# Causal attention inside a two-layer block on one Trainium2 core: sums in every step, turnings by column tiles, an earlier first half, packed narrow maxima

## The chip, the core and the metric

The kernel runs on one NeuronCore of a Trainium2 chip. The metric is the device time of one launch in microseconds (us); lower is better. The engines are TensorE (PE; PEld is its weight loader), VectorE (DVE), ScalarE (ACT), GpSimd (POOL) and SyncE (SP), whose queue issues DMAs.

## What is computed

Two layers over x of shape (2, 2048, 256). Only the attention of the second layer is touched by the change:

```python
def _L0_ffn_ref(x, ln1_w, ln2_w, wqkv, wo, gate_w, w13, w2):
    h = _rmsnorm(x, ln1_w)
    qkv = jnp.einsum('bsh,oh->bso', h, wqkv)          # 16 query heads, 4 key/value heads, 16 wide
    ...
    q = _apply_rope(q, cos, sin); k = _apply_rope(k, cos, sin)
    scores = jnp.einsum('bqhd,bkhd->bhqk', q, k) * scale
    scores = jnp.where(causal[None, None], scores, jnp.finfo(scores.dtype).min)
    probs = jax.nn.softmax(scores, axis=-1)
    attn = jnp.einsum('bhqk,bkhd->bqhd', probs, v).reshape(B, S, NH * HD)
    x = x + jnp.einsum('bso,ho->bsh', attn, wo)
    ...                                               # then a mixture of 8 experts, 2 a token
```

## The kernel before

`stage6` holds this attention. It starts at about 264 us of the span and its last sums are done shortly before 1170 us; stages 1 to 4 (the first layer) come ahead of it, `stage7` and `stage8` (routing, experts) behind it.

**Groups, chunks, steps.** The 2 batches times 4 key heads make 8 groups of 4 query heads. A group's 2048 queries are 4 chunks of 512. A step is one chunk against one key tile of 128, so a group has 4 + 8 + 12 + 16 = 40 steps, and there are 320. On the diagonal only the last 512, 384, 256 or 128 columns count. The table `STEPS` numbers them; a group begins at a multiple of 40, its chunks at 0, 4, 12 and 24 behind it.

**One step.** `pair(n, ...)` makes the scores of two heads on PE, in four column tiles of 32 (`tile_position=(0, at)`), with a mask of 128 columns added on the diagonal (L1602). ACT takes the exponentials (L1715) out of three score banks `pS` into `prob`, a ring of 4 steps. `values(n)` adds the step's weighted sums of all four heads into one bank `pO`, in float32, one head per column tile (L1617). PE is in order. In loop pass n it issues: maxima, scores of step n+1 for heads 0 and 1, maxima, *sums*, maxima, scores for heads 2 and 3, maxima, and `chunk_out` where one is due. The five places for maxima are called `some(0)` to `some(4)`.

**When the sums run.** In an even pass the sums of two steps, in an odd one none:

```python
while summed < n and (n % 2 == 0 or plan.last_unit_step < n < plan.wide or n >= last_step - 1):
    values(summed)
    summed += 1
```

Every chunk starts at an even step. So at a chunk's start n, pass n ends the old chunk (sums of n-2 and n-1), pass n+1 has no sums, and the first sums of the new chunk, which overwrite `pO`, come in pass n+2.

**Maxima ahead of time.** Softmax subtracts the row maximum in the score product itself, so every query row's maximum must be known first. "Units" do this: PE forms query by key scores of one head, one query tile and up to 512 keys in a bank of `pM` (L1565), and DVE reduces it: L1772 for a full unit, L1768 with the causal mask added for the last part of a row, which is 128, 256, 384 or 512 wide. Four `pM` banks go round; PE waits for the bank's last reader. `background()` lists the units in order, `schedule()` spreads them over the steps by `cost()`; chunks 0 and 1 of group 0 and ten units of chunk 2 come ahead of step 0 (`plan.before`). A chunk's maxima are negated and split in three bf16 parts (POOL), turned once on PE (L1555, item "M"), copied by ACT (L1679) and put into `QT` by SP (L1397).

**The chunk's end.** DVE, behind all units of pass n, copies `pO` to `oS` (L1788). PE turns `oS` in `chunk_out` at the end of pass n+1 (L1626, four 128 by 128 turnings), and DVE divides and stores (L1795, L1797). `values` of a chunk's first step waits for the copy (`s.o_out`).

**Before step 0.** PE turns and projects 16 pairs of token tiles (L1524, L1534); DVE and POOL rotate them. DVE then splits group 0's keys and queries in three bf16 parts (L1350 to L1354: keys, heads 0 and 1, heads 2 and 3), all 16 tiles of a batch at once, and SP turns each by a DMA transpose into `KT` (L1378) and `QT` (L1386, one a head). PE meanwhile projects pairs 8 to 13; pairs 14 and 15 stand between the first units (`plan.front`).

Of the kernel before, what the change touches and what calls it, by code (L numbers as in the profile page):

```python
# [22 lines left out]
BF16 = mybir.dt.bfloat16  # L23
# [7 lines left out]
P = 128  # L31
# [1114 lines left out]
BANKS = 4  # L1146
NSC = 3
# [14 lines left out]
def background():  # L1162

    items = []
    for gi in range(NG):
        for c in range(CH):
            items += [("U", gi, h, qt, part) for h in range(GRP) for qt in range(4 * c, 4 * c + 4) for part in range(c + 1)]
# [12 lines left out]
def cost(item):  # L1180
    return unit_width(item[3], item[4]) + 110 if item[0] == "U" else 300
# [49 lines left out]
class Plan:  # L1231


    def __init__(self):
# [4 lines left out]
        self.front = pairs[:PAIRS_AHEAD] + [x for n, unit in enumerate(units)  # L1239
                                            for x in (pairs[PAIRS_AHEAD + n // 4:PAIRS_AHEAD + n // 4 + 1] if n % 4 == 3 else []) + [unit]]  # L1240
# [25 lines left out]
def stage6(nc, sb, ps, sem, env, base_env):  # L1266
# [7 lines left out]
    with ExitStack() as ctx:  # L1274
# [33 lines left out]
        pMb = [pM[:, k, :].bitcast(BF16) for k in range(BANKS)]  # L1308
# [3 lines left out]
                 "vv_init", "mpad", "norm1", "qchain", "mchain", "first_chain", "first_copied")  # L1312
# [7 lines left out]
        mrow_in = [sem(f"c_mrow_in{n}") for n in range(2)]  # L1320
        keys_in = sem("c_keys_in")
# [34 lines left out]
        def split_queries(ns, ch, copied, t0, g, h0, h1, room):  # L1356
            at = g * GRP * HD
            q = QKV[:, t0:t0 + TB, at + h0 * HD:at + h1 * HD].rearrange("p t (h d) -> p t h d", d=HD)
            split(ns, ch, copied, q, lambda n: Qt[:, h0:h1, :, n * HD:(n + 1) * HD].rearrange("p h t d -> p t h d"), PARTS_Q,
                  [r[:, :, h0 * HD:h1 * HD].rearrange("p t (h d) -> p t h d", d=HD) for r in room])  # L1360

        with nc.Block() as block:
            @block.sync
            def _(sp):
# [4 lines left out]
                def turned_in(gi):  # L1369
                    if gi >= 2:  # L1370
                        sp.wait_ge(s.pv, NS_ * (gi - 1))
                    if gi:
                        sp.wait_ge(s.qchain, 10 * (gi - 1) + 5)
                        sp.wait_ge(s.kparts, 6 * (gi - 1) + 3)
                    else:
                        sp.wait_ge(s.tile_pad, 3)
                        sp.wait_ge(f.first_ready, 1)
                    sp.dma_start_transpose(KT[:, gi % 2, :].rearrange("p (t n) -> p t n", n=P),  # L1378
                                           Kt[:, :, :].rearrange("p t n -> p (t n)")).then_inc(keys_in, 16)
                    if gi:  # L1380
                        sp.wait_ge(s.qchain, 10 * gi)
                        sp.wait_ge(s.kparts, 6 * gi)
                    for h in range(GRP):
                        if gi == 0:
                            sp.wait_ge(f.first_ready, 2 + h // 2)
# [3 lines left out]
                turned_in(0)  # L1389
# [15 lines left out]
            def _(pool):  # L1405
# [44 lines left out]
                pool.wait_ge(f.turned_pool, NPOOL)  # L1450
                mch = Chain(pool, s.mchain)

                def prepare(gi):
                    t0, g = gi // NKV * TB, gi % NKV
                    pool.wait_ge(keys_in, 16 * gi)
# [62 lines left out]
            def _(pe):  # L1518
# [7 lines left out]

                def project(i):
                    pe.wait_ge(f.xT_out, i + 1)
                    for j in range(2):
                        t = 2 * i + j  # L1530
                        if t >= NSC:
                            pe.wait_ge(f.qkv_out, t - NSC + 1)
                        for c in range(C):
                            last = nc.tensor.matmul(pS[:, t % NSC, 0:QKVW], xT[:, i % 2, j, c, :], wqkvT[:, c, :],  # L1534
                                                    start=(c == 0), stop=(c == C - 1))
                        last.then_inc(f.qkv_mm, 1)

                def projected_pair(i):
                    if i + 1 < NP:
                        turn(i + 1)  # L1540
                    project(i)

# [6 lines left out]
                def beside(item):  # L1549
                    kind = item[0]  # L1550
                    bank = take(item)
                    if kind == "M":
                        k = item[1]
                        pe.wait_ge(s.mparts, k + 1)
                        nc.tensor.transpose(pMb[bank][:, 0:P], mpart[:, k % CH, :, :].rearrange("p t n -> p (t n)"),  # L1555
                                            identb[:, :]).then_inc(s.m_mm, 1)
                        return
                    _, gi, h, qt, part = item
                    par = gi % 2
                    if qt == 0:  # L1560
                        pe.wait_ge(keys_in, 16 * gi + 16)
                        pe.wait_ge(queries_in[h], 16 * gi + 16)
                    w = unit_width(qt, part)
                    for at in QUARTERS:
                        last = nc.tensor.matmul(pM[at:at + 32, bank, 0:w], QT[0:ROWS, par, h, qt * P + at:qt * P + at + 32],  # L1565
                                                KT[0:ROWS, par, 512 * part:512 * part + w], start=True, stop=True,
                                                tile_position=(0, at))
# [65 lines left out]
                for item in plan.front:  # L1633
                    if item[0] == "P":
                        projected_pair(item[1])
                    else:
# [6 lines left out]
                summed = 0  # L1643
                for n in range(len(STEPS)):
# [945 lines left out]
```

## Time and profile before

| | |
|---|---|
| time, median of 3 runs | 1695.01 us (1689.81 to 1696.64) |
| the profiled execution | 1690.36 us, its span 1688.6 us |
| PE / DVE / ACT / POOL busy in the span | 1585.4 / 1167.7 / 924.3 / 559.7 us |
| PE, DVE, ACT busy in 304 to 342 us (before step 0) | 30.36, 28.84, 7.60 of 38 us, granted clock 0.79 |
| PE, DVE, ACT busy in 360 to 450 us (group 0) | 85.86, 84.99, 58.98 of 90 us, granted clock 1.00 |

Rows of the trace give the start in us of the span, the time busy, engine, line, operation and how many (x4), and in brackets the idle time before and who ended it. PE's matmuls are pipelined: a row's busy time includes the way through the array, so the true pace is the distance from one start to the next. Four matmuls on four column tiles start within 15 ns of each other and are called a set here. A float32 set of the sums has two records per matmul.

### The profile page before, as it was taken

The page shows a single profiled execution, that of the slowest core. Times are in us where ns is not written, and L with a number is a line of the kernel's source. Part 1 is how long each engine was busy: PE and PEld are TensorE (multiplying, and loading weights), DVE is VectorE, ACT ScalarE, POOL GpSimd, SP SyncE. Part 2 cuts the span into 40 slices and gives each one's busy share as a digit, 9 for nine tenths or more (in the row PEclk, how much of TensorE's full clock was granted, in tenths as well). Part 3 has the DMA queues.
Part 4 walks back from the last instruction along what each step waited for, and adds up shares of the span by engine and source line. Part 5 has one row for each costly group of instructions (what it writes and reads, how often), then busy time and mean ns, then how long its engine had stood idle before and what let it go on. Part 6 is the DMA issues. An engine that isn't in the chain of part 4 may idle for free. (4 is left out here: it accounts for less than half of the span.)

```text
span 1688.6 us, 47816 instructions
## 1 busy us (share of the span) xinstructions
PE 1585.4 (94%) x18160; PEld 833.0 (49%) x18160; DVE 1167.7 (69%) x3195; ACT 924.3 (55%) x2069; POOL 559.7 (33%) x843
## 2 busy tenths in 40 slices
PE   7899997899999999999999999999984999999996
PEld 3367664433444444444444444434873555555554
DVE  5732688799999898988989899861783433444342
ACT  6034553246777677776777777778662333333331
POOL 2541237253614203021030300000475344454443
PEclk9999998889999999999999999999995999999999
DMA  5000000304040120403004030000477777777774
GB/s 168 1 7 20 1 2 7 63 2 65 3 65 3 28 40 3 65 4 50 18 3 65 4 65 3 3 3 30 143 257 240 126 129 131 130 127 131 128 128 68
DMA packets 253418, 106.94 MB, mean 63 GB/s; under 512 B 209600, under 2 KB 249032, under 8 KB 253192
## 3 DMA queue, kind: packets, MB, share of 16 engines
q1 hardware_dynamic: 234448, 80.62, 23.1%
q0 software_dynamic: 13392, 18.49, 6.4%
q10 hardware_dynamic: 5352, 4.76, 0.8%
q8 instruction: 148, 2.42, 0.6%
q14 instruction: 78, 0.64, 0.1%
HBM read 30.88 MB, written 23.67 MB: 32 GB/s over the span
## 5 line engine op out<-in xcount | busy, mean ns | idle before, releaser
L1715 ACT ACTIVATE prob<-pS 128x512 f32<-128x512 f32 (+1 forms) x1244 | 572.5, 551 | 232.4 <-PE pS L1602 155.3
L1772 DVE TENSOR_REDUCE mx<-pM 128x1 f32<-128x512 f32 x768 | 501.6, 685 | 50.1 <-PE pM L1565 46.8
L1565 PE MATMUL pM<-KT,QT 96*32 96x512 bf16 (+3 forms) x5120 | 444.0, 355 | 16.4 <-DVE mx L1772 5.6
L1597 PE MATMUL pS<-QT,KT 99*32 99x512 bf16 (+3 forms) x4976 | 421.8, 352 | 3.4 <-DMA QT<-mrow 1.6
L2478 PE MATMUL bank<-w13T,QKV 128*128 x568 | 256.9, 596 | 16.6 <-ACT QKV L2505 16.6
L1617 PE MATMUL pO<-prob,VV 128*32 128x512 f32 (+3 forms) x2560 | 261.9, 528 | 0.0
L1768 DVE CUSTOM_DVE_ANT_0 junk<-pM,mask_row 128x128 bf16<-128x128 f32 (+3 forms) x512 | 240.0, 483 | 29.8 <-PE pM L1565 29.4
L1597 PEld LDWEIGHTS pS<-QT,KT 99*32 99x32 bf16 x4976 | 130.7, 95 | 195.1 <-ACT prob L1715 123.2
L1491 POOL CAST mpart<-mneg 128x16 bf16<-128x16 f32 x32 | 6.3, 198 | 621.1 <-DVE mneg L1780 621.1
L2538 DVE TENSOR_TENSOR QKV<-QKV,bank 128x512 f32<-128x512 f32 x71 | 48.8, 687 | 232.7 <-issue 200.9
L1565 PEld LDWEIGHTS pM<-KT,QT 96*32 96x32 bf16 x5120 | 135.2, 96 | 140.7 <-DVE mx L1772 49.3
L2459 POOL DMA_INDIRECT out_dram<-QKV x71 | 111.6, 1572 | 197.1 <-ACT QKV L2520 137.8
L2478 PEld LDWEIGHTS bank<-w13T,QKV 128*128 128x128 f32 x568 | 108.6, 191 | 124.4 <-issue 120.9
L2520 ACT ACTIVATE QKV<-bank,QKV 128x256 f32<-128x256 f32 x71 | 33.7, 474 | 207.6 <-DMA out_dram<-QKV 147.4
L2489 PE MATMUL bank<-w2T,QKV 128*128 x568 | 134.4, 379 | 2.4 <-DVE QKV L2552 2.4
L2489 PEld LDWEIGHTS bank<-w2T,QKV 128*128 128x128 f32 x568 | 107.8, 190 | 47.2 <-issue 36.2
L1617 PEld LDWEIGHTS pO<-prob,VV 128*32 128x32 f32 x2560 | 74.1, 109 | 108.3 <-issue 56.5
L1602 PE MATMUL pS<-mask_kq,identb 128*32 128x128 bf16 x2004 | 114.4, 221 | 0.0
L2447 POOL COPY QKV<-QKV 128x512 uint16<-128x512 uint16 x71 | 82.6, 1164 | 17.4 <-issue 10.0
L1948 POOL DMA_INDIRECT queue<-QKV x64 | 67.3, 1051 | 20.9 <-issue 17.4
L1602 PEld LDWEIGHTS pS<-mask_kq,identb 128*32 128x32 bf16 x2004 | 53.8, 97 | 28.0 <-issue 2.2
L2505 ACT COPY QKV<-QKV 128x512 uint16<-128x512 uint16 x71 | 53.5, 754 | 19.3 <-DMA QKV<-QKV 19.3
(362 smaller groups left out, 1968.4 us busy)
## 6 DMA issues: line engine op xcount, KB each, us to landing
raw<-in_ffn_w_dram SPq DMA_DIRECT2D x48, 256.0 KB
QKV<-queue SPq DMA_DIRECT2D x71, 136.0 KB, 2.6
out_dram<-x ACTq DMA_DIRECT2D x8, 512.0 KB
x<-_attn_hidden_states_dram SPq DMA_DIRECT2D x14, 256.0 KB, 5.5
QKV<-QKV SPq DMA_TRANSPOSE x142, 3.2
QT<-mrow SPq DMA_DIRECT2D x128, 3.0 KB
out_dram<-QKV POOLq DMA_INDIRECT x71, 3.9
wc_s<-in_attn_Wc_dram SPq DMA_DIRECT2D x1, 1024.0 KB, 8.3
```

The source lines that it names most:

```text
L1565: last = nc.tensor.matmul(pM[at:at + 32, bank, 0:w], QT[0:ROWS, par, h, qt * P + at:qt * P + at + 32], KT[0:ROWS, par, 512 * part:512 * pa ...
L1597: last = nc.tensor.matmul(into[at:at + 32, lo:512], KT[0:ROWS + 3, par, kt * P + at:kt * P + at + 32], QT[0:ROWS + 3, par, h, 512 * c + lo ...
L1602: last = nc.tensor.matmul(into[at:at + 32, lo:lo + P], identb[:, at:at + 32], mask_kq[:, :], start=False, stop=True, tile_position=(0, at))
L1617: last = nc.tensor.matmul(pO[32 * h:32 * h + 32, lo:512], VV[:, gi % 2, kt, :], prob[:, n % RING, h, lo:512], start=(kt == 0), stop=(kt == ...
L1715: nc.scalar.activation(prob[:, n % RING, h, lo:512], scores_at(p)[:, lo:512], ACT.Exp, scale=SCALE).then_inc(s.head_exp, 1)
L1768: nc.vector.tensor_tensor_reduce(junk[:, plan.count[item] % 2, 0:w], pM[:, plan.bank[item], 0:w], mask_row[:, 512 - w:512], 1.0, -3e38, AL ...
L1772: nc.vector.reduce_max(mx[:, h, qt, part:part + 1], pM[:, plan.bank[item], 0:w], AX.X).then_inc(s.unit_max, 1)
L1948: nc.gpsimd.indirect_dma_start(out=v.queue[:, :], out_offset=bass.IndirectOffsetOnAxis(ap=slots[:, t, a:a + 1], axis=0), in_=QKV[:, t, 0:R ...
L2447: nc.gpsimd.tensor_copy(xp[:, j % 2, :].rearrange("p (a n) -> p a n", a=2), apart(xq[:, j % R, 0:H], C)).then_inc(s.x_parts, 1)
L2459: nc.gpsimd.indirect_dma_start(out=v.out_rows[:, :], out_offset=bass.IndirectOffsetOnAxis(ap=tail[:, j % RT, E:E + 1], axis=0), in_=y[:, j ...
L2478: last = nc.tensor.matmul(pH[:, j % 2, a, :], xqT[:, j % 2, c * P:(c + 1) * P], w13T[:, c, bass.ds(e * (2 * FFN) + a * FFN, FFN)], start=( ...
L2489: last = nc.tensor.matmul(pY[:, j % 2, 0:H], gT[:, j % 2, f * P:(f + 1) * P], w2T[:, f, bass.ds(e * H, H)], start=(f == 0), stop=(f == FC ...
```

## The change

1. `values(n - 1)` runs in every pass n: the sums of one step each time.
2. Both turnings in the loop go by column tiles. "M" is 4 matmuls of 32 columns on 4 tiles instead of one 128 by 128 turning; `chunk_out` is 16 float32 matmuls against `ident` instead of 4 turnings.
3. Group 0's keys and queries are split and turned in two halves: tiles 0 to 7 on DVE, tiles 8 to 15 on POOL, behind its rotations, with DMA transposes of half the width. SP issues five transposes for the first half, then five for the second, and only then the puts of maxima.
4. In group 0 (`PACKED = 1`) the last part of a row that is 128 wide is formed for four heads in one bank, and that of 256 for two; PE adds the mask by one more set, and DVE reduces all heads in one plain L1772-like instruction.
5. Pairs 14 and 15 are no longer done as two blocks between the first units; their turning ("X") and their four projections ("T") stand singly between units 4, 8, 14, 20 and 26.

```diff
+            if gi < PACKED:
+                for h in range(GRP):
+                    items += [("U", gi, (h,), qt, part) for qt in range(4 * c, 4 * c + 4) for part in range(c + 1)
+                              if part < c or qt % 4 >= 2]
+                    if h % 2:
+                        items.append(("U", gi, (h - 1, h), 4 * c + 1, c))
+                items.append(("U", gi, tuple(range(GRP)), 4 * c, c))
...
+        single = {4: ("X", NP - 1), 8: ("T", T - 4), 14: ("T", T - 3), 20: ("T", T - 2), 26: ("T", T - 1)}
...
+                sp.wait_ge(s.tile_pad, 3)
+                turned_first(SOON, (f.first_ready, 1), [(f.first_ready, 2 + h // 2) for h in range(GRP)], keys_first, queries_first)
+                sp.wait_ge(s.late_chain, 5)
+                turned_first(LATER, (s.late_copied, 3), [(s.late_chain, 10)] + [(s.late_copied, 6)] * (GRP - 1), keys_in, queries_in)
...
+                late = Chain(pool, s.late_chain)
+                split_first_keys(nc.gpsimd, late, s.late_copied, LATER)
+                split_queries(nc.gpsimd, late, s.late_copied, 0, 0, 0, GRP, [rem[:, r] for r in range(2)], LATER)
...
-                        nc.tensor.transpose(pMb[bank][:, 0:P], mpart[:, k % CH, :, :].rearrange("p t n -> p (t n)"),
-                                            identb[:, :]).then_inc(s.m_mm, 1)
+                        for j, at in enumerate(QUARTERS):
+                            last = nc.tensor.matmul(pM[at:at + 32, bank, 0:P], mpart[:, k % CH, j, :], identb[:, :], start=True,
+                                                    stop=True, tile_position=(0, at))
...
+                    if packed:
+                        squares = pM[:, bank, 0:len(heads) * w].rearrange("p (h n) -> p h n", n=w)[:, :, w - P:w]
+                        for at in QUARTERS:
+                            last = nc.tensor.matmul(squares[at:at + 32], mask_kq[:, at:at + 32],
+                                                    identb[:, :].unsqueeze(1).to_broadcast([P, len(heads), P]),
+                                                    start=False, stop=True, tile_position=(0, at))
...
-                        last = nc.tensor.transpose(pM[:, bank, j * P:(j + 1) * P], oS[:, j * P:(j + 1) * P], ident[:, :])
+                        for at in QUARTERS:
+                            last = nc.tensor.matmul(pM[at:at + 32, bank, j * P:(j + 1) * P], oS[:, j * P + at:j * P + at + 32],
+                                                    ident[:, :], start=True, stop=True, tile_position=(0, at))
...
-                    while summed < n and (n % 2 == 0 or plan.last_unit_step < n < plan.wide or n >= last_step - 1):
-                        values(summed)
-                        summed += 1
+                    if n:
+                        values(n - 1)
...
+                    if n > 1:
+                        nc.vector.tensor_reduce(mx[:, h:h + n, qt, part], pM[:, plan.bank[item], 0:n * w].rearrange("p (h n) -> p h n", n=w),
+                                                AX.X, ALU.max).then_inc(s.unit_max, 1)
```

PE's order around a chunk's start shows where the sums go. This is PE before, from pass 132 of the loop (the end of a second chunk) to the turning of `oS` in pass 133; `pO<-prob,VV` are sums, `pM<-KT,QT` units, `pS` scores and masks:

```order
L1617 MATMUL pO<-prob,VV 32x512 x4
L1617 MATMUL pO<-prob,VV 32x128 x4
L1565 MATMUL pM<-KT,QT 32x512 x4
L1597 MATMUL pS<-QT,KT 32x512 x4
L1565 MATMUL pM<-KT,QT 32x512 x4
L1597 MATMUL pS<-QT,KT 32x512 x8
L1602 MATMUL pS<-mask_kq,identb 32x128 x4
L1565 MATMUL pM<-KT,QT 32x256 x4
L1597 MATMUL pS<-QT,KT 32x512 x4
L1602 MATMUL pS<-mask_kq,identb 32x128 x4
L1565 MATMUL pM<-KT,QT 32x512 x8
```

And PE of the change at the same place, from the old chunk's last sums to just behind the new chunk's first:

```order
L1664 MATMUL pO<-prob,VV 32x128 x4
L1605 MATMUL pM<-KT,QT 32x512 x4
L1644 MATMUL pS<-QT,KT 32x512 x4
L1605 MATMUL pM<-KT,QT 32x512 x4
L1644 MATMUL pS<-QT,KT 32x512 x8
L1649 MATMUL pS<-mask_kq,identb 32x128 x4
L1605 MATMUL pM<-KT,QT 32x256 x4
L1644 MATMUL pS<-QT,KT 32x512 x4
L1649 MATMUL pS<-mask_kq,identb 32x128 x4
L1605 MATMUL pM<-KT,QT 32x512 x4
L1664 MATMUL pO<-prob,VV 32x512 x4
L1605 MATMUL pM<-KT,QT 32x512 x4
```

The 512 wide sums ahead have gone one pass up, and the new chunk's first sums now stand in pass 133, between its two units of 512, one pass earlier than before.

PE ahead of step 0, before, from the projection of pair 13 on:

```order
L1534 MATMUL pS<-wqkvT,prob 128x384 x4
L1565 MATMUL pM<-KT,QT 32x128 x4
L1565 MATMUL pM<-KT,QT 32x256 x4
L1565 MATMUL pM<-KT,QT 32x384 x4
L1524 MATMUL pO<-ident,x 128x128 x4
L1534 MATMUL pS<-wqkvT,prob 128x384 x4
L1565 MATMUL pM<-KT,QT 32x512 x4
```

And in the change:

```order
L1561 MATMUL pS<-wqkvT,prob 128x384 x4
L1605 MATMUL pM<-KT,QT 32x384 x4
L1605 MATMUL pM<-KT,QT 32x512 x4
L1605 MATMUL pM<-KT,QT 32x384 x4
L1605 MATMUL pM<-KT,QT 32x512 x4
L1552 MATMUL pO<-ident,x 128x128 x4
L1605 MATMUL pM<-KT,QT 32x256 x8
L1612 MATMUL pM<-identb,mask_kq 32x2x128 x4
L1605 MATMUL pM<-KT,QT 32x384 x4
```

Four units of two heads now stand ahead of the first piece of projection work, which is a turning alone, and the 256 wide parts of two heads share a bank with one mask set.

## Rows read from the trace of the kernel before

**Rows 1.** Windows: busy us (and count) of each engine, clock, DMA share, GB/s

```profile
674.67:777.17 102.50, 101.61 (x1888) 43.93 (x1876) 92.33 (x241) 73.16 (x166) 18.51 (x37) 1.00 0.18 29
1150.00:1170.00 20.00, 18.55 (x304) 7.19 (x296) 0.69 (x1) 18.01 (x42) 0.00 (x0) 1.00 0.01 2
```

**Rows 2.** Groups by form on PE, 674.67 to 777.17 us: busy us, mean ns

```profile
L1565 PE MATMUL pM<-KT,QT 96*32 96x512 bf16 x452 | 43.6, 381 | 0.5 <-DVE mx L1772 0.2
L1597 PE MATMUL pS<-QT,KT 99*32 99x512 bf16 x448 | 41.8, 383 | 0.1
L1617 PE MATMUL pO<-prob,VV 128*32 128x512 f32 x224 | 27.3, 592 | 0.0
```

**Rows 3.** The same view of DVE: the last part of a row, 128 wide

```profile
L1768 DVE CUSTOM_DVE_ANT_0 junk<-pM,mask_row 128x128 bf16<-128x128 f32 x16 | 4.5, 282 | 0.0
```

**Rows 4.** Waits, same stretch: us in total, times, longest

```profile
ACT prob L1715 <- PE pS L1602: 19.8, 16, 2.2
PEld pS L1597 <- ACT prob L1715: 16.2, 57, 0.4
...
PEld pM L1565 <- DVE mx L1772: 4.1, 14, 0.5
```

**Rows 5.** Timeline around one pair of sums, 603 to 606 us

```profile
603.57 1.89 PE L1617 MATMUL pO<-prob,VV 128*32 128x512 f32 x16
...
605.29 0.39 PE L1565 MATMUL pM<-KT,QT 96*32 96x512 bf16 x4
...
605.95 0.60 ACT L1715 ACTIVATE prob<-pS 128x512 f32<-128x512 f32 x1 [1.61 <-PE pS L1597]
```

**Rows 6.** Timeline at a chunk's start (step 132), 700 to 706 us

```profile
700.69 1.25 PE L1617 MATMUL pO<-prob,VV 128*32 128x512 f32 x16
...
701.76 0.39 PE L1565 MATMUL pM<-KT,QT 96*32 96x512 bf16 x4
...
703.36 0.61 PE L1565 MATMUL pM<-KT,QT 96*32 96x512 bf16 x8
703.41 0.68 DVE L1788 COPY oS<-pO 128x512 f32<-128x512 f32 x1
...
704.67 0.66 PE L1626 MATMUL pM<-ident,oS 128*128 128x128 f32 x4
705.26 0.40 PE L1597 MATMUL pS<-QT,KT 99*32 99x512 bf16 x4
```

**Rows 7.** Timeline at a group's start (step 120), 674 to 675 us

```profile
674.59 0.39 PE L1565 MATMUL pM<-KT,QT 96*32 96x512 bf16 x4
674.67 0.68 DVE L1788 COPY oS<-pO 128x512 f32<-128x512 f32 x1
```

**Rows 8.** Timeline around one turning of maxima, 477 to 479 us

```profile
477.67 0.39 PE L1597 MATMUL pS<-QT,KT 99*32 99x512 bf16 x4
477.99 0.23 PE L1555 MATMUL pM<-identb,mpart 128*128 128x128 bf16 x1
478.15 0.40 PE L1597 MATMUL pS<-QT,KT 99*32 99x512 bf16 x4
```

**Rows 9.** Timeline of POOL and DVE rotating at once, 289 to 291 us, and DVE alone

```profile
289.93 1.11 POOL L1337 TENSOR_TENSOR bys_pool<-QKV,sinb 128x320 f32<-128x320 f32 x1
...
290.24 1.15 DVE L1337 TENSOR_TENSOR prob<-QKV,sinb 128x320 f32<-128x320 f32 x1
...
302.53 0.48 DVE L1337 TENSOR_TENSOR prob<-QKV,sinb 128x320 f32<-128x320 f32 x1
```

**Rows 10.** Timeline ahead of step 0: transposes, first units, step 0's scores

```profile
310.68 10.70 SPq L1386 DMA_TRANSPOSE QT<-Qt  x4
...
315.21 0.51 PE L1565 MATMUL pM<-KT,QT 96*32 96x128 bf16 x12 [4.00 <-DMA QT<-Qt]
...
320.96 0.69 DVE L1768 CUSTOM_DVE_ANT_0 junk<-pM,mask_row 128x512 bf16<-128x512 f32 x1 [4.34 <-PE pM L1565]
...
348.82 0.62 PE L1597 MATMUL pS<-QT,KT 99*32 99x512 bf16 x4
```

More of the change, by code:

```diff
@@ L1146 @@
 BANKS = 4
+PACKED = 1
 NSC = 3
@@ L1180, in cost @@
 def cost(item):
[L1181 removed]
+    return len(item[2]) * unit_width(item[3], item[4]) + 110 if item[0] == "U" else 300
 def schedule():
@@ L1238, in __init__ @@
         pairs = [("P", i) for i in range(NP // 2, NP)]
-        self.front = pairs[:PAIRS_AHEAD] + [x for n, unit in enumerate(units)
-                                            for x in (pairs[PAIRS_AHEAD + n // 4:PAIRS_AHEAD + n // 4 + 1] if n % 4 == 3 else []) + [unit]]
+        single = {4: ("X", NP - 1), 8: ("T", T - 4), 14: ("T", T - 3), 20: ("T", T - 2), 26: ("T", T - 1)}
+        self.front = pairs[:PAIRS_AHEAD] + [x for n, unit in enumerate(units) for x in ([single[n]] if n in single else []) + [unit]]
         for s in range(len(STEPS)):
@@ L1320, in stage6 @@
         mrow_in = [sem(f"c_mrow_in{n}") for n in range(2)]
+        keys_first = sem("c_keys_first")
+        queries_first = [sem(f"c_queries_first{h}") for h in range(GRP)]
         keys_in = sem("c_keys_in")
@@ L1541, in projected_pair @@
                     project(i)
+                waited = set()
                 def take(item):
@@ L1557, in beside @@
+                        last.then_inc(s.m_mm, 1)
                         return
-                    _, gi, h, qt, part = item
+                    _, gi, heads, qt, part = item
                     par = gi % 2
[L1560 to L1567, printed above, removed]
+                    stage = (gi, qt >= TB // 2) if gi == 0 else (gi, True)
@@ new lines, in beside @@
+                    keys, queries = (keys_in, queries_in) if stage[1] else (keys_first, queries_first)
+                    for h in heads:
+                        if stage + (h,) not in waited:
+                            pe.wait_ge(keys, 16 * gi + 16)
+                            pe.wait_ge(queries[h], 16 * gi + 16)
+                            waited.add(stage + (h,))
+                    w, packed = unit_width(qt, part), len(heads) > 1
+                    for j, h in enumerate(heads):
+                        for at in QUARTERS:
+                            last = nc.tensor.matmul(pM[at:at + 32, bank, j * w:j * w + w],
+                                                    QT[0:ROWS, par, h, qt * P + at:qt * P + at + 32],
+                                                    KT[0:ROWS, par, 512 * part:512 * part + w], start=(j == 0), stop=not packed,
+                                                    tile_position=(0, at))
@@ L1746, in _ @@
                 first = Chain(dve, s.first_chain)
-                split(nc.vector, first, s.first_copied, QKV[:, 0:TB, NH * HD:(NH + 1) * HD],
-                      lambda n: Kt[:, :, n * HD:(n + 1) * HD], PARTS_K, [rem[:, r, :, 0:HD] for r in range(2)])
+                split_first_keys(nc.vector, first, s.first_copied, SOON)
                 dve.wait_ge(s.first_copied, 3)
@@ L1751, in _ @@
                 for half in range(2):
-                    split_queries(nc.vector, first, s.first_copied, 0, 0, 2 * half, 2 * half + 2, [rem[:, r] for r in range(2)])
+                    split_queries(nc.vector, first, s.first_copied, 0, 0, 2 * half, 2 * half + 2, [rem[:, r] for r in range(2)], SOON)
                     dve.wait_ge(s.first_copied, 6 + 3 * half)
```

85 lines of the change are left out of this document (52 added, 33 removed).

## The prediction

> **What bounds the kernel now.** I read the windows first, then PE's groups, the waits, and last the timeline at the places that the change touches. In one whole group, from one copy of `pO` to the next 40 steps on, 102.50 us pass; PE is busy 101.61 of them, DVE 92.33, ACT 73.16 [rows 1]. PE looks full, but a busy time holds the way through the array, so I count what PE needs by the pace of its sets. Two steps' sums take from 603.57 to 605.29 us, 1.72 us, and are eight passes of 512 columns [rows 5]: 0.215 us a pass, with a little issue 0.218 for a bf16 set of 512, and in proportion 0.165, 0.11 and 0.058 for 384, 256 and 128. A step's 512 wide sums cost 0.86.
>
> A group has (452 + 448) / 4 = 225 sets of 512 [rows 2], 49.1 us. The code gives 16 units and 16 score sets of each narrower width: 32 x (0.165 + 0.11 + 0.058) = 10.7 us. It gives 64 mask sets, 3.7 us. Sums are 28 steps of 512 (224 records of 8 a step, [rows 2]), 24.1 us, and four each of 384, 256 and 128, 5.1 us. A maxima turning: the score set at 477.67 should end its pace at 477.89, the turning starts at 477.99, the next set at 478.15 [rows 8], so 0.26 us. A turning of `oS` takes 0.59 to the next set [rows 6] and I add the same 0.10 at its start: 0.69. Four of each are 3.8 us. The sum is 96.5 us, so **PE stands still for about 6.0 us a group.** The waits say for whom: the score banks' weight loads wait for ACT 57 times, the units' for DVE 14 times, while ACT itself is starved for 19.8 us behind masks alone [rows 4]. Both come from the sums in pairs: for 1.72 us no scores and no units come. ACT's mean exponential is 73.16 / 160 = 0.46 us [rows 1]; it empties its three banks in 1.4 us and idles 1.61 us [rows 5]; then scores come faster than ACT takes them, and PE waits. I put 4 of the 6.0 to ACT and 2 to DVE, by their counts.
>
> **The change, part by part.**
>
> *Sums in every pass.* The same sums, in twice as many blocks. What does one more block cost? The set after the pair starts at 605.29, no later than 1.72 us of passes ask [rows 5], and a 512 and a 128 wide step take 700.69 to 701.76, 1.07 us = 0.86 + 0.21 [rows 6]. So nothing; upper bound 0.01 a block. The block shrinks to 0.86 us, less than the 1.4 us of work in ACT's three banks, and PE gives four scores in a pass of some 2.5 us, where ACT needs 1.8 to 2.2. The waits for ACT should nearly all go; of those for DVE about half, as DVE stays at 92 of some 100 us. Left: about 1.1 us a group. Gain 4.9; bounds 0 (the waits move elsewhere) and 6.0.
>
> *What that makes late.* The first sums of a chunk now come one pass earlier, before the pass's last maxima and scores, and they overwrite `pO`, which DVE copies behind all units of the pass before. Behind them stand, in order on PE, scores for heads 2 and 3 and the units, and behind those ACT and DVE. At step 132 the sums would stand between the two units at 703.36, that is at 703.58; the copy starts at 703.41 and lasts 0.68, to 704.09 [rows 6]: PE waits 0.5 and some 0.1 for the signal. At a group's start they would stand at 674.59, the copy ends at 675.35 [rows 7]: 0.76 + 0.1. Moved sums leave DVE a shorter block to catch up in, which adds up to one unit, 0.3 or so. I take 1.1 at a group's start, 0.9 and 0.6 at the next two chunks and 0.1 at the last, whose last passes are light: 2.7 us a group. Bounds: 0, and for a DVE with four full banks ahead of the copy: a unit is 92.33 / 160 = 0.58 us of DVE [rows 1], so 4 x 0.58 + 0.68, less the 1.0 us of a half pass that PE has to issue anyway, 2.0 at each of four starts, 8 us.
>
> *Turnings.* Maxima: a set of 128 at 0.058 and no gap, for 0.26: -0.20. `oS`: 4 x 4 float32 matmuls are four sets of the kind of the 128 wide sums, 0.21 each [rows 6]: 0.86 for 0.69, +0.17. Their weight loads are those of the sums and lie under the passes. Together -0.1 us a group: nothing. The gaps at a turning agree with the Trainium skill (TensorEngine Tiling, "Key Properties": changing the tiling mode drains the engine); that sums beside scores have none also agrees, both being 128 by 32 tiles. Against the turning speaks the Trainium skill, "TensorE: Matmul & The Clock Gate", "Terms", by which transpose mode is 4 times faster for float32: by it the four sets would take 4 x 0.43 = 1.7 us.
>
> So a middle group saves 4.9 - 2.7 + 0.1 = 2.3 us, and I take **2.0**, for the extra lag of DVE: six groups, 12 us. Group 7 has units in its first half only; in its end ACT is busy 18.01 of 20 us [rows 1] and sets the pace, so 2 us. Group 0 is as much DVE's as PE's; its packed maxima save DVE some 0.5 us a chunk (four parts of 128 take 4 x 0.28 [rows 3], one reduction of 512 about the 0.68 of the copy of the same width; the pairs of 256 give little) and cost PE 0.4 us of mask sets and more narrow passes. With part of the smoother sums: 2.5 us.
>
> *Ahead of step 0.* Before, the first transposes of queries are issued at 310.68, PE waits 4.00 us for them until 315.21, DVE then idles 4.34 us behind pair 14, and step 0 begins at 348.82 [rows 10]. Pair 15 stands between units in the same way; I estimate 6 us of idle DVE for both. From the first unit on DVE has 58 units to reduce until step 0 and sets the pace. The single projections can hide in its time: one is about a third of the block that cost 4.34, and four banks hold 4 x 0.58 = 2.3 us. PE is slow here, though (the granted clock falls to half, 1.2 GHz, after PE has waited). I count 3 of the 6 us as saved. Half the tiles halve the elements of DVE's split but keep its 24 instructions; I estimate it three quarters as long, some 3 us less. But POOL now splits at the same time. When both rotate, DVE's 0.48 us product takes 1.15, to just after POOL's ends [rows 9]. With 24 DVE instructions and 16 of POOL's side by side I expect 3 to 5 us of such waits: the split's gain is gone, and the half-width transposes give 1 to 1.5 us less on the way. The start of the units stays near 315. The Trainium skill ("SBUF — State Buffer") makes the shared port an exclusive lock held for a whole instruction; the 1.15 agrees, and by it copies and casts wait too. POOL's late half is done near 318 by my estimate. SP's second five transposes, each half of 10.70 / 4 [rows 10], take 6.7 us more, to 325, and the first put of maxima stands behind them; but chunk 0's maxima are not there much earlier, and the units of tile 8 on come more than 10 us later. Taken together: **3.5 us**, bounds 0 and 9.
>
> **The sum.** 12 + 2 + 2.5 + 3.5 = 20 us, from the profiled execution's 1690.4 us to 1670.4. Its time is 4.6 us under the median of the runs shown and near their lowest; the median might thus come out between 1670 and 1675, and I say 1672.
>
> **The rivals.**
>
> *The copy eats the gain.* DVE comes to most chunk starts with two or three banks full and PE waits 1.5 us, not 0.7: 6 us a group instead of 2.7. The loop then gains nothing; 3.5 + 2 remain: about 1688. For it: DVE at 92 of 102.5 us, 95% once the group is shorter. Against: at the two starts looked at, one of them a group's, the copy would end only 0.5 and 0.8 us behind the place of the sums [rows 6, 7].
>
> *Slower, by the same wait.* It decides from (4.9 + 0.1) / 4 = 1.25 us a start in the loop, and with what is won at both ends from 1.9 us. At the bound of 2.0 everywhere and a quarter more of PE's waits left: about 1698.
>
> *Slower turnings of `oS`.* If float32 through 32 column tiles cost 1.7 us a chunk, 31 x 1.0 = 31 us are lost: 1701. Against: the 128 wide sums, same width, kind and tiles, at 0.21 [rows 6].
>
> *All waits go.* PE never waits for ACT or DVE, the copy is in time as PE's wait lets DVE catch up, and the time ahead of step 0 shrinks by 9: 6.0 x 7 + 9, less 9 us that still go at starts, is 42 us: about 1648.
>
> *It doesn't do what it says:* ACT is starved by masks and narrow steps, not by the pairs. Then the copy's wait is all that is new: 1690 + 16 - 5, about 1701. Against: the 1.61 us right behind a pair [rows 5].
>
> **Chances and range.** Forecast with its neighbourhood (1660 to 1681) 0.60; all waits go (1640 to 1660) 0.14; the copy eats the gain (1681 to 1692) 0.17; the three slower ones together 0.09. A measurement of this kernel tells about 0.5% (8 us) from no change. Faster by more: the first two, and a third of the copy's case at its fast end, 0.79; within 0.5%: 0.14; slower: 0.07. The range leaves out half of the fastest case and the slow ones: 1653 to 1688.
>
> **What would show it.** Right: in a middle group about 100.5 us instead of 102.5; sums in blocks of 0.86 us; ACT's idle spells under 0.7 us; PE waits of 0.5 to 1.1 us for the copy of `pO` ahead of the first sums of a chunk, as a new row; four `oS` sets of 0.21; no gap at either turning; step 0 near 345. Wrong: waits for the copy above 1.5 us; sets of `oS` above 0.3; waits for ACT still there in the middle groups; a first unit later than 317, or maxima waiting on SP's queue.

## The result, and the profile after

The changed kernel takes 1681.44 us in the median (1680.93 to 1683.85), beside 1695.24 us of the kernel before on the same chip (1689.81 to 1696.64): a ratio of 0.9938, interval 0.9917 to 0.9958. It is faster, by 0.6% (the two medians alone would give 0.8%), where I had forecast 1.4% and 1672 us. The profiled execution took 1680.93 us, its span 1679.2 us; the profiled one of before had 1690.36 and 1688.6.

I first cut both spans at the same places: the first scores of step 0, and DVE's copies of `pO` of each group's last chunk. One group is then the time from one such copy to the next, as in [rows 1].

| stretch | before | after | forecast of the gain | gain |
|---|---|---|---|---|
| to step 0 | 348.8 | 346.1 | 3.5 | 2.7 |
| group 0 (to its last copy) | 120.8 | 114.7 | 2.5 | 6.1 |
| groups 1 to 6 | 614.3 | 612.0 | 12 | 2.3 |
| group 7 | 84.9 | 84.9 | 2 | 0 |
| behind it | 519.8 | 521.4 | 0 | -1.6 |

The last row moves between 516.5 and 522.7 us over all kernels of this study, whose code there is one and the same. Most of what is missing, 9.7 us, is in groups 1 to 6: a middle group's 102.5 us became 102.0, not 100.5. Group 7 lacks another 2; group 0 gave 3.6 more than forecast. Windows of the group that answers to the first of [rows 1], in the profile after (busy us and count of PE, PEld, DVE, ACT, POOL):

```profile
664.86:766.89 102.03, 98.74 (x2000) 52.99 (x2000) 91.94 (x242) 74.72 (x165) 18.43 (x37) 1.00 0.18 29
```

PE is busy for 2.9 us less (98.74 for 101.61), but the group is only 0.5 shorter, so PE is now seen idle for 3.3 us of it, not 0.9. Who is waited for, in the same stretch (us in total, times, longest), beside [rows 4]:

```profile
ACT prob L1770 <- PE pS L1649: 15.3, 19, 2.1
PEld pS L1644 <- ACT prob L1770: 12.0, 44, 0.5
...
PEld pO L1664 <- ACT prob L1770: 4.3, 4, 1.4
...
PE pO L1664 <- ACT prob L1770: 2.8, 3, 1.2
PEld pM L1605 <- DVE mx L1825: 2.4, 8, 0.3
PEld pM L1605 <- DVE mx L1829: 1.6, 6, 0.4
```

L1664 is the line of the sums. Their wait, four times a group, is new. It is put down to ACT, but ACT was done; the timeline at the group's start says what ended it:

```profile
664.36 0.66 ACT L1770 ACTIVATE prob<-pS 128x256 f32<-128x256 f32 x2
664.86 0.68 DVE L1845 COPY oS<-pO 128x512 f32<-128x512 f32 x1
665.46 0.68 DVE L1829 TENSOR_REDUCE mx<-pM 128x1 f32<-128x512 f32 x1
665.62 0.19 PEld L1664 LDWEIGHTS pO<-prob,VV 128*32 128x32 f32 x8 [1.35 <-ACT prob L1770]
665.65 1.06 PE L1664 MATMUL pO<-prob,VV 128*32 128x512 f32 x8 [1.15 <-ACT prob L1770]
...
666.97 0.69 DVE L1825 CUSTOM_DVE_ANT_0 junk<-pM,mask_row 128x512 bf16<-128x512 f32 x1 [0.83 <-PE pM L1605]
...
667.14 0.77 ACT L1770 ACTIVATE prob<-pS 128x256 f32<-128x256 f32 x2 [2.12 <-PE pS L1649]
```

ACT ends at 665.02, the copy at 665.54, the sums start at 665.65. The last two rows matter as well: behind the stall both DVE (0.83 us) and ACT (2.12 us) run dry, so neither uses the time.

To put numbers on it I took each distance between the starts of two successive sets of PE, less the pace of the first (0.217 us for 512 columns of bf16, and in proportion), and added up what is left, sorted by what the second set is; the turnings and their gaps are apart. Mean of groups 1 to 6, us a group:

| kernel | a group | waits at score and unit banks | first sums of a chunk |
|---|---|---|---|
| before | 102.5 | 6.3 | 0 |
| after | 102.0 | 2.2 | 3.7 |
| forecast | 100.5 | 1.1 | 2.7 |

Of the values at the banks 0.9 us (before) and 0.5 us (after) are distances too long by under 0.03 us each, which need not be waits. Split by bank, the waits at score banks (for ACT) fell from 4.0 to 1.8 us and those at unit banks (for DVE) from 2.4 to 0.4.

The two turnings themselves are as forecast. `oS`, in the profile after, and what runs dry behind it:

```profile
595.70 1.08 PE L1674 MATMUL pM<-ident,oS 128*32 128x128 f32 x32
...
596.57 0.43 PE L1644 MATMUL pS<-QT,KT 99*32 99x512 bf16 x4
...
596.84 0.26 DVE L1852 RECIPROCAL den<-pM 128x16 f32<-128x16 f32 x1 [0.37 <-PE pM L1674]
...
597.10 0.60 ACT L1770 ACTIVATE prob<-pS 128x512 f32<-128x512 f32 x1 [0.55 <-PE pS L1644]
```

It is 0.87 us to the next set with no gap ahead of it. Before it was 0.59 [rows 6] and a gap of 0.11, since a mask set of 0.055 starts ahead of the turning's 704.67 at

```profile
704.51 0.23 PE L1602 MATMUL pS<-mask_kq,identb 128*32 128x128 bf16 x4
```

DVE and ACT both wait behind the turning. The maxima:

```profile
673.79 0.39 PE L1644 MATMUL pS<-QT,KT 99*32 99x512 bf16 x4
673.79 0.11 PEld L1589 LDWEIGHTS pM<-identb,mpart 128*32 128x32 bf16 x4
674.01 0.23 PE L1589 MATMUL pM<-identb,mpart 128*32 128x128 bf16 x4
674.16 0.10 PEld L1644 LDWEIGHTS pS<-QT,KT 99*32 99x32 bf16 x4 [0.27 <-ACT prob L1770]
674.17 0.40 PE L1644 MATMUL pS<-QT,KT 99*32 99x512 bf16 x4
```

The gap ahead is gone (673.79 to 674.01 is the pace of 512 columns). But the next set starts 0.16 us on, as in [rows 8]: the turning would have let it start after 0.06, and now its weights wait for ACT. By the Trainium skill ("TensorEngine Tiling (Array Packing)", "Key Properties"), changing the tiling mode drains the engine. The gaps of some 0.1 us ahead of and behind a transpose [rows 8] agree, and so do the gaps ahead of both turnings, which are gone here.

### The profile page after: what moved, and what is told of

It reads as the page before. It is cut to its first block and busy times, and to the rows that moved or that the text cites. A ratio compares the mean times of both kernels' runs of the same rounds, so it can differ in the third digit from the quotient of the medians.

```text
span 1679.2 us, 49865 instructions
## 1 busy us (share of the span) xinstructions
PE 1565.5 (93%) x19200; PEld 905.1 (54%) x19200; DVE 1164.2 (69%) x3143; ACT 934.3 (56%) x2069; POOL 571.0 (34%) x859
## 5 line engine op out<-in xcount | busy, mean ns | idle before, releaser
L1770 ACT ACTIVATE prob<-pS 128x512 f32<-128x512 f32 (+1 forms) x1244 | 583.7, 545 | 213.5 <-PE pS L1649 119.3
L1605 PE MATMUL pM<-KT,QT 96*32 96x512 bf16 (+3 forms) x5120 | 464.6, 352 | 8.1 <-DMA QT<-Qt 5.0
L1664 PE MATMUL pO<-prob,VV 128*32 128x512 f32 (+3 forms) x2560 | 293.3, 528 | 22.0 <-ACT prob L1770 21.1
L1825 DVE CUSTOM_DVE_ANT_0 junk<-pM,mask_row 128x128 bf16<-128x128 f32 (+1 forms) x480 | 229.5, 493 | 23.8 <-PE pM L1605 22.5
L1644 PEld LDWEIGHTS pS<-QT,KT 99*32 99x32 bf16 x4976 | 144.9, 96 | 166.8 <-ACT prob L1770 94.5
L1605 PEld LDWEIGHTS pM<-KT,QT 96*32 96x32 bf16 x5120 | 150.4, 97 | 144.4 <-issue 44.3
L2577 ACT ACTIVATE QKV<-bank,QKV 128x256 f32<-128x256 f32 x71 | 33.6, 473 | 208.0 <-DMA out_dram<-QKV 126.8
L1649 PE MATMUL pS<-mask_kq,identb 128*32 128x128 bf16 x2004 | 121.7, 220 | 0.0
L1664 PEld LDWEIGHTS pO<-prob,VV 128*32 128x32 f32 x2560 | 77.7, 110 | 66.8 <-ACT prob L1770 33.4
L2504 POOL COPY QKV<-QKV 128x512 uint16<-128x512 uint16 x71 | 83.8, 1180 | 17.7 <-issue 10.4
L1649 PEld LDWEIGHTS pS<-mask_kq,identb 128*32 128x32 bf16 x2004 | 61.7, 97 | 30.1 <-issue 3.9
```

Source lines behind the costliest of these rows:

```text
L1605: last = nc.tensor.matmul(pM[at:at + 32, bank, j * w:j * w + w], QT[0:ROWS, par, h, qt * P + at:qt * P + at + 32], KT[0:ROWS, par, 512 * p ...
L1644: last = nc.tensor.matmul(into[at:at + 32, lo:512], KT[0:ROWS + 3, par, kt * P + at:kt * P + at + 32], QT[0:ROWS + 3, par, h, 512 * c + lo ...
L1649: last = nc.tensor.matmul(into[at:at + 32, lo:lo + P], identb[:, at:at + 32], mask_kq[:, :], start=False, stop=True, tile_position=(0, at))
L1664: last = nc.tensor.matmul(pO[32 * h:32 * h + 32, lo:512], VV[:, gi % 2, kt, :], prob[:, n % RING, h, lo:512], start=(kt == 0), stop=(kt == ...
L1770: nc.scalar.activation(prob[:, n % RING, h, lo:512], scores_at(p)[:, lo:512], ACT.Exp, scale=SCALE).then_inc(s.head_exp, 1)
L1825: nc.vector.tensor_tensor_reduce(junk[:, plan.count[item] % 2, 0:w], pM[:, plan.bank[item], 0:w], mask_row[:, 512 - w:512], 1.0, -3e38, AL ...
```

## The experiments

Theory A: the trade was mis-sized. Sums in every pass free nearly the forecast time at the banks, the wait for the copy of `pO` takes most of it back, and the turnings cost what `oS` adds while what the maxima save is covered. Against it: B, turnings and the narrow sets hide a larger gain of the sums; C, the wait for the copy is time that PE would lose at the banks anyway; D, both turnings count with PE's own time; E, the form of the maxima's turning is to blame. All kernels below compute the whole output. Stretches are from their profiles, cut as above; "a group" is the common length of groups 1 to 5, of which the sixth falls short by up to 0.9 us. "banks" and "first sums" are worked out as in the table above, us a group. Each ratio is to the kernel before on the same chip.

| kernel | step 0 | group 0 | groups 1 to 6 | a group | banks | first sums | ratio |
|---|---|---|---|---|---|---|---|
| before | 348.8 | 120.8 | 614.3 | 102.5 | 6.3 | 0 | 1 |
| after | 346.1 | 114.7 | 612.0 | 102.0 | 2.2 | 3.7 | 0.9938 |
| e1, before + sums | 353.1 | 116.6 | 608.6 | 101.5 | 1.7 | 3.5 | 0.9936 |
| e2, after, pairs | 342.9 | 118.5 | 618.4 | 103.1 | 6.8 | 0 | 1.0000 |
| e3, first sums late | 348.8 | 115.9 | 597.7 | 99.6 | 2.8 | 0.7 | 0.9842 |
| e4, copy mid | 346.2 | 113.7 | 594.3 | 99.1 | 2.7 | 0.3 | 0.9815 |
| e12, copy at 4/5 | 346.7 | 115.3 | 601.5 | 100.2 | 2.3 | 1.9 | 0.9870 |
| e5, before + `oS` | 352.6 | 123.9 | 619.0 | 103.3 | 6.2 | 0 | 1.0034 |
| e6, before + maxima | 351.9 | 123.4 | 613.4 | 102.3 | 6.8 | 0 | 0.9993 |
| e7, e4 + `oS` turned as before | 349.2 | 114.2 | 590.1 | 98.4 | 2.7 | 0.3 | 0.9786 |
| e8, e4 + e3 | 346.6 | 115.4 | 600.8 | 100.2 | 4.1 | 0 | 0.9862 |
| e9, e7 unpacked | 345.9 | 115.3 | 589.8 | 98.3 | 2.7 | 0.3 | 0.9794 |
| e10, e7, pairs in front | 349.4 | 114.6 | 589.9 | 98.3 | 2.7 | 0.3 | 0.9796 |
| e11, e7, copy on ACT | 346.6 | 111.7 | 592.9 | 98.8 | 3.2 | 0 | 0.9810 |

**e1_sums_only and e2_pairs_back**, one part alone and the same part undone:

```
-                    while summed < n and (n % 2 == 0 or plan.last_unit_step < n < plan.wide or n >= last_step - 1):
-                        values(summed)
-                        summed += 1
+                    if n:
+                        values(n - 1)
```

> The kernel before with the sums of every pass in that pass, and nothing else of the change. Theory A (the trade was mis-sized): in a middle group the waits at the banks fall by some 4 us and the first sums of a chunk wait some 3.7 us for the copy of pO, as in the changed kernel; groups of 102.0 us, step 0 where it was, group 0 shorter by 2 to 4 us, group 7 longer by 1. Together 4 to 6 us less than before, ratio 0.997. Theory B (the turnings and the narrow sets hide a gain of the sums): more than 10 us less, ratio 0.994 or below. If the sums of every pass bring nothing at all, 1.000.

> The changed kernel with the sums in pairs of steps again. Theory A: middle groups of 102.5 us as before, PE's waits at score and unit banks back at about 5 us a group, no wait of sums for the copy; the 2.7 us ahead of step 0 and some 2.5 us of group 0 stay. 5 to 6 us less than before, ratio 0.9967, so 4 us above the changed kernel. Theory B (all gain is in the sums): ratio 1.000.

Measured: e1 0.9936 (0.9915 to 0.9956), e2 1.0000 (0.9987 to 1.0014). The middle group of e1, and of e2:

```profile
672.70:774.10 101.40, 98.39 (x1876) 47.75 (x1876) 91.73 (x241) 74.64 (x165) 18.43 (x37) 1.00 0.18 29
```

```profile
667.70:770.80 103.10, 102.08 (x2012) 46.64 (x2000) 92.29 (x241) 73.13 (x165) 18.49 (x37) 1.00 0.18 29
```

The sums alone give 1.0 us a middle group (102.5 to 101.5), and the rest of the change takes 0.5 to 0.6 of it back (101.5 to 102.0, 102.5 to 103.1). Both ratios are the ones that theory B had named (0.994 or below, and 1.000), and not A's 0.997 and 0.9967. I had expected a middle group of 102.0 in e1 and 102.5 in e2. So B is right in part: the rest of the change does hide a part of what the sums gain. A is right in kind: the waits at the banks fall and the wait for the copy comes, in e1 alone too. From step 0 to the last copy e1 gains 10.4 us, after 8.4, and e2 loses 2.7. By the times, the sums are all of the measured gain. At the banks they free 4.6 us a group (6.3 to 1.7), at the copy 3.5 are lost: 1.1, which is the 1.0.

**e3_first_sums_late, e4_copy_mid and e12_copy_four_fifths**, the same wait met from PE's side and, in two sizes, from DVE's. e3:

```
+                    first = n > 1 and STEPS[n - 1][2] == 0
-                    if n:
+                    if n and not first:
                         values(n - 1)
...
+                    if first:
+                        values(n - 1)
```

e4 (e12 has 4 for 3):

```
-                    for x in plan.beside[n]:
-                        beside(x)
+                    extra = plan.beside[n]
+                    for x in extra[:3 * len(extra) // 5]:
+                        beside(x)
                     if n and kt == 0:
                         chunk(CH * gi + c - 1, n)
+                    for x in extra[3 * len(extra) // 5:]:
+                        beside(x)
```

> The changed kernel, but the first sums of each chunk (which wait for the copy of pO) stand behind the second score pair of their pass, not ahead of it: half a pass, some 1.0 us, later. Theory A (the wait for the copy, 0.92 us at a start, is a loss of its own): it goes nearly whole, a middle group falls from 102.0 to 98.5 to 99.5 us, the kernel to about 1664 us, ratio 0.982. Theory C (the wait is time in which DVE catches up and PE would wait for it anyway, at the unit banks): PE's waits for DVE and ACT grow by as much, a group stays at 101.5 to 102.0, 1678 to 1681 us, ratio 0.993.

> The changed kernel, but DVE copies pO after three fifths of the units of the pass, not behind all of them: one or two units of 0.58 us earlier. Theory A: the wait of the first sums falls from 0.92 to 0.2 to 0.4 us a start, a middle group from 102.0 to about 99.5 to 100, the kernel to about 1668, ratio 0.985; the units behind the copy come later by its 0.68 us and cost at most 0.3 us a start. Theory C: the wait moves to the unit banks, a group of 101.5 to 102, ratio 0.993.

> The changed kernel with the copy of pO after four fifths of the units of its pass: one unit earlier at three of a group's four starts, none at the fourth. If the wait of the first sums follows DVE's place in its queue, it falls by one unit (0.6 us) a start: 3.7 to about 2.0 us a group, a group of 100.3 to 100.8 between 102.0 and 99.05, ratio 0.988. If DVE were idle there and only pv or the semaphore held the copy: 102.0, ratio 0.9938.

Measured: 0.9842 (0.9822 to 0.9862), 0.9815 (0.9795 to 0.9836) and 0.9870 (0.9842 to 0.9898). C falls: the wait for the copy was a loss of its own. (A had named 0.982, 0.985 and 0.988: e3 gave a little less, e4 more.) With the copy ahead of two units the group's start reads, in e4,

```profile
658.03 0.68 DVE L1845 COPY oS<-pO 128x512 f32<-128x512 f32 x1
...
658.81 1.07 PE L1664 MATMUL pO<-prob,VV 128*32 128x512 f32 x8
```

and PE stands for 0.26 us, where it stood for 1.36. The size follows DVE's queue: at the four starts of a group the wait is 1.36, 1.00, 1.03 and 0.30 us in after; 0.75, 0.40, 0.43 and 0.30 with one unit fewer ahead of the copy at the first three (e12: 0.60 each, what a unit costs DVE); 0.26, 0, 0 and 0 in e4, with two fewer at the first three and one fewer at the fourth. Of the 3.4 us that went in e4, 2.9 came out of the group; 0.5 came back at the banks (2.2 to 2.7).

**e5_os_columns_only and e6_maxima_columns_only**, each turning alone in the kernel before. e5 is the first of these two edits, e6 the second (with ACT's copy to `mrow` from the float32 bank):

```
-                        last = nc.tensor.transpose(pM[:, bank, j * P:(j + 1) * P], oS[:, j * P:(j + 1) * P], ident[:, :])
+                        for at in QUARTERS:
+                            last = nc.tensor.matmul(pM[at:at + 32, bank, j * P:(j + 1) * P], oS[:, j * P + at:j * P + at + 32],
+                                                    ident[:, :], start=True, stop=True, tile_position=(0, at))
...
-                        nc.tensor.transpose(pMb[bank][:, 0:P], mpart[:, k % CH, :, :].rearrange("p t n -> p (t n)"),
-                                            identb[:, :]).then_inc(s.m_mm, 1)
+                        for j, at in enumerate(QUARTERS):
+                            last = nc.tensor.matmul(pM[at:at + 32, bank, 0:P], mpart[:, k % CH, j, :], identb[:, :], start=True,
+                                                    stop=True, tile_position=(0, at))
+                        last.then_inc(s.m_mm, 1)
```

> The kernel before with the turning of oS alone by column tiles. It makes PE's stretch at a chunk start 0.88 us for 0.69, 0.75 us a group. Theory A (that is not covered, since DVE waits there for oS and ACT runs dry; what the maxima save is covered): a middle group of 103.2 us for 102.5, and 5 us more in all, ratio 1.003. Theory D (both turnings cost and save what PE's own time says): the same 103.2 here, and 101.7 with the maxima alone. Theory E (the group's 0.5 us come from elsewhere, from the maxima's form): 102.5 here.

> The kernel before with the turning of the maxima alone by column tiles: 0.06 us for 0.27, four times a group. Theory A (it stands where PE waits for ACT or DVE soon after anyway): a middle group stays at 102.3 to 102.5, the waits at the banks grow by what the gaps lose, ratio 1.000. Theory D: 101.7, ratio 0.997. Theory E: 103.0, ratio 1.002.

Measured: 1.0034 (1.0018 to 1.0050) and 0.9993 (0.9977 to 1.0010). A middle group of e5, and of e6:

```profile
683.00:786.30 103.30, 102.41 (x2000) 46.82 (x1988) 92.39 (x241) 73.11 (x165) 18.43 (x37) 1.00 0.18 29
```

```profile
679.90:782.30 102.40, 101.37 (x1900) 43.80 (x1888) 92.23 (x241) 73.17 (x166) 18.43 (x37) 1.00 0.16 29
```

`oS` adds 4 x 0.19 = 0.75 us to PE's time and 0.8 to the group, in full. The maxima take 4 x 0.20 = 0.8 off PE's time and 0.15 off the group; the waits at the banks grow from 6.3 to 6.8, as A has it. E falls with e5, and D, which fits e5, falls with e6.

**e7_copy_mid_os_transpose** is e4 with the transposes of `oS` of before.

> The changed kernel with the copy of pO after three fifths of the units (as the run before) and oS turned by transposes again. Theory A: 0.5 to 0.7 us a group less than the 99.05 of the copy moved alone, so 98.4, some 5 us in all, 1656 us, ratio 0.979. Theory E: 99.05, ratio 0.982.

Measured: 0.9786 (0.9768 to 0.9803), 1656.58 us, the best kernel here, by 2.1% faster than before. The waits of a middle group in it:

```profile
PEld pS L1644 <- ACT prob L1768: 13.1, 47, 0.5
ACT prob L1768 <- PE pS L1649: 12.9, 20, 1.1
...
PEld pM L1605 <- DVE mx L1823: 3.1, 9, 0.7
PEld pM L1605 <- DVE mx L1827: 2.9, 10, 0.4
```

Of the sums, one row is left:

```profile
PEld pO L1664 <- ACT prob L1768: 0.3, 1, 0.3
```

ACT's longest wait behind a mask is 1.1 us, for 2.1 in after.

**e8_copy_mid_first_late** has both moves.

> The changed kernel with both: copy of pO after three fifths of the units, and the first sums of a chunk behind the second score pair. If the wait for the copy was all there was to win, nothing is left of it (0.2 us a group remained with the copy moved alone) and the later sums only make the next block come closer behind: a group of 98.9 to 99.4, ratio 0.9815. If more distance still helps: 98.5 or less.

Measured: 0.9862 (0.9842 to 0.9882), and 100.2 us a group, longer than with either move alone (99.6, 99.1) and than both of my cases; by its ratio it is told apart from e4 but not from e3. The first sums wait 0, but PE now waits 2.0 us a group at unit banks, for 0.64 in e3 (here and below gaps over 0.03 us alone, so that these are some 0.5 us below the table's banks). Little was left to win at the copy, 0.3 us a group; why late sums and late units together cost more at the unit banks stays open.

**e9_no_packing, e10_pairs_in_front and e11_copy_on_act** take e7 as their base: `PACKED = 0`; the list of before for projections among the units; and, where DVE's two calls of `chunk` go, a `chunk` of ACT (`nc.scalar.copy(oS[:, :], pO[:, :])` behind the same waits), called in its loop:

```
+                        if head is None and n and STEPS[n][2] == 0:
+                            chunk(CH * STEPS[n][0] + STEPS[n][1] - 1, n) 
```

> The best kernel so far (copy of pO after three fifths of the units, oS by transposes, all else as changed) without the packed narrow maxima of group 0. From the pair before and pairs back, the packing is worth 2.3 us and the 0.8 that the oS turning costs there: about 3 us from step 0 to the copy of group 0's last chunk (114.2 us with it, 117 without), 1659.5 us in all, ratio 0.9805. If packing is worth nothing: 114.2 and 0.9786.

> The best kernel so far with projections in pairs among the units ahead of step 0, as before (pairs 14 and 15 after every fourth unit). My forecast put 3 of 6 us of idle DVE to the singles. The profiles so far have 34.3 us from the first unit to step 0 with pairs and 32.8 with singles, and 3.5 us from the earlier first unit. So 1.5 us more here than the 33.4 of the kernel it comes from, ratio 0.9795; if the forecast's 3 us were right, 36.5 us and 0.9804; if the pairs hide as well, 33.4 and 0.9786.

> The best kernel so far, but ACT copies pO, between the exponentials of heads 1 and 2 of the pass in which a chunk's last sums are. ACT is busy for 74 of 99 us of a group, DVE for 92. The wait of a chunk's first sums stays away (0.3 us a group or less), DVE loses 4 x 0.68 = 2.7 us a group of work, and PE's waits for unit banks (0.64) and part of those for score banks go: a group of 97.6 to 98.0 for 98.4, ratio 0.976. Rival: the exponentials of heads 2 and 3 behind the copy come 0.5 us later and PE waits for score banks instead: 98.5 to 99, ratio 0.979.

Measured: 0.9794 (0.9768 to 0.9820), 0.9796 (0.9769 to 0.9823) and 0.9810 (0.9783 to 0.9836), none told apart from e7 by its time. In the profiles group 0 is 1.1 us shorter with packing (115.3 to 114.2), where I had expected 3, and from the first unit to step 0 it is 33.2 us with pairs and 33.4 with singles. Single profiles of these stretches differ by more than that (last section), so neither part is shown to be worth anything, nor to be worth nothing. The copy on ACT takes from one engine and gives to the other: DVE is busy for 89.9 us a group in place of 91.4 and waits at unit banks fall from 0.64 to 0.17, but those at score banks rise from 1.5 to 2.5, and the group is 98.8 us, as my rival there had it.

## Why the prediction went wrong

The direction, the wait that the change would create, and its place were right; the size was not. By its own steps:

- **What PE needs, 96.5 us a group**: right. 102.5 less 6.3 of waits is 96.2 before, 102.0 less 2.2 and 3.7 is 96.1 after.
- **Sums in every pass, 4.9 us a group**: nearly in sum, e1 frees 4.6, but by luck in its parts. I had the waits for ACT nearly all gone and half of those for DVE left. In e1 those for ACT fall from 4.0 to 1.5 and those for DVE from 2.4 to 0.2. "Waits for ACT still there in the middle groups" was one of my signs of being wrong, and it came.
- **What that makes late, 2.7 us a group**: the step that failed first. It is 3.5 in e1 and 3.7 in after, and of the terms of a group it missed by most. I had 1.1, 0.9, 0.6 and 0.1 at the four starts, and 1.36, 1.00, 1.03 and 0.30 came. I had put the place of the sums against the copy's time as they stood in the kernel before, 0.08 us apart at a group's start [rows 7]. But PE now reaches the sums at 664.29 (665.65 less 1.36), 0.57 us ahead of the copy's start at 664.86, and for this shift of 0.49 I had added 0.3. That DVE's queue ahead of the copy sets the wait is shown by e12 and e4. Why PE comes earlier against it is my reading: the waits at the banks had kept PE back with DVE, and as they went (unit banks 2.4 to 0.4), PE met DVE at the copy instead. The gain of one term lengthened the wait of the next.
- **Turnings, "together -0.1 us a group: nothing"**: the step that failed second. Each is timed right on PE, 0.87 for a forecast 0.86 and 0.06 for 0.058. But I added a cost and a saving of PE's time as if both reached the group's. `oS` stands where ACT and DVE are dry, and its 0.75 us cost 0.8 (e5); the maxima stand ahead of a score set that waits for ACT, and their 0.8 us gave 0.15 (e6). In after that is +0.5 us a group.
- So **a middle group saves 2.3, taken as 2.0**, became 4.6 - 3.5 - 0.5 = 0.6, of which 0.5 is seen over a group, and 12 us became 2.3. Group 7's 2 us became 0: it is 84.4 in e1, so 0.5 from the sums, lost again in after.
- **Group 0, 2.5 us**: 6.1. Sums alone account for 4.2 (e1), where I had counted part of 2.5; there DVE was waited for most (its units' banks, gaps over 0.03 us, 10.7 us before, 5.2 in e1, 3.5 in after). e2, with all but the sums, has 2.3. These are single profiles, and the clock matters here (below).
- **Ahead of step 0, 3.5 us**: 2.7, right in sum and wrong in its parts. These rows are the start of the keys' split and the transpose of the keys, before and then after, and last the first transpose of queries in after (before: 310.68, [rows 10]).

```profile
303.65 0.29 DVE L1350 CAST Kt<-QKV 128x256 bf16<-128x256 f32 x1
306.62 2.04 SPq L1378 DMA_TRANSPOSE KT<-Kt  x1
```

```profile
302.92 0.23 DVE L1360 CAST Kt<-QKV 128x128 bf16<-128x128 f32 x1
305.48 1.34 SPq L1400 DMA_TRANSPOSE KT<-Kt  x1
309.01 2.62 SPq L1404 DMA_TRANSPOSE QT<-Qt  x2
```

  From the split's start to the queries' first transpose it is 7.0 us before and 6.1 after: the split gained 0.9, mostly cancelled as I said. From there to the first unit it is 4.5 and 3.4, so the half-width transposes gave 1.1, for 1 to 1.5. The other 0.7 us was there when the split began. From the first unit to step 0 it is 33.6 and 33.7: the 3 us of the singles did not show.
- **The rival's 1.7 us for four `oS` sets**, 0.43 each, does not come out of the factor it was put to. By the Trainium skill ("TensorE: Matmul & The Clock Gate", "Terms"), transpose mode is 4 times faster for float32; four times the 0.59 us that the transposes take is, as an estimate, 2.4 us a chunk, 1.7 more than the 0.69 of before, and 52 us over 31 chunks, not 31 us. Measured, the four transposes pace at 0.59 us and the four column tiled turnings at 0.87: 1.5 times, and the measurement decides. That the transposes are the faster agrees.

The rival "the copy eats the gain" (6 us a group, 1688) is nearer in the loop than the forecast; what kept the kernel away from 1688 is mainly group 0.

## What to carry to other kernels

When a change takes away the wait that held two engines together, the one set free comes earlier to its next meeting with the other; read the next wait's size from their queues, not from where both stood before. Then look at the order on the other engine too: a copy that others wait for belongs ahead of the work that nobody waits for yet, which here was worth twice what the change itself was (0.9938 to 0.9815). Ask of a saving or a cost on the busiest engine what stands behind it: here 0.8 us saved ahead of a set that waited for ACT gave 0.15, and 0.75 us spent where ACT and DVE stood dry cost 0.8.

## What the runs showed of the hardware

The changed kernel and e2 have the same code up to step 0, but from the first unit to there e2 took 29.0 us and the changed kernel 33.7. In the first, PE was busy for 8.45 of the 9 us from 308 on, and the granted clock is 0.97 over the next 25 us; in the second it was busy for 4.89 of 9, and the granted clock is 0.77. Windows of e2, and then of after:

```profile
308.00:317.00 9.00, 8.45 (x64) 4.50 (x62) 6.52 (x22) 4.45 (x8) 7.65 (x16) 1.00 0.74 143
317.00:342.00 25.00, 20.44 (x240) 7.52 (x236) 23.22 (x54) 2.48 (x5) 5.70 (x17) 0.97 0.30 56
```

```profile
308.00:317.00 9.00, 4.89 (x39) 1.97 (x37) 7.64 (x19) 2.09 (x4) 6.03 (x8) 0.86 0.46 88
317.00:342.00 25.00, 21.96 (x224) 8.53 (x224) 20.57 (x49) 2.48 (x5) 1.08 (x6) 0.77 0.41 65
```

The same projection of a single tile then is, in e2 and in after (2.4 and 1.2 GHz),

```profile
318.31 1.56 PE L1561 MATMUL pS<-wqkvT,prob 128*128 128x384 f32 x4
```

```profile
319.69 2.93 PE L1561 MATMUL pS<-wqkvT,prob 128*128 128x384 f32 x4
...
323.22 0.69 DVE L1825 CUSTOM_DVE_ANT_0 junk<-pM,mask_row 128x512 bf16<-128x512 f32 x1 [2.85 <-PE pM L1605]
```

and DVE, which sets the pace there, waits for it. Such differences come and go between executions of one kernel: keys' transposes are issued near 306 us or near 309, in kernels with and without the change, and in e5 and e6 the clock was 0.87 in the first 13 us behind chunk 0's copy, with a group 0 that is 3.0 and 2.5 us longer than before, more than the 0.8 us of a turning there. The profiled executions of e1, e5 and e6 are the longest of their runs, that of before (1690.36) is near its shortest, and the stretches ahead of group 1 cannot be compared closely between them. One profile of group 0 or of the stretch ahead of it cannot tell less than some 3 us, and my 6.1 and 2.7 us stand under that doubt; groups 1 to 5 repeat within 0.6 us in every profile.
